# Second attention of a two-layer model: heads in eight sets of two, a new key order, and group 0's operands loaded in pieces

### What does this kernel compute?

```python
B, S, D = x.shape            # 2, 2048, 128
H = N_HEADS                  # 16
hd = D // H                  # 8
q = (x @ Wq.T).reshape(B, S, H, hd).transpose(0, 2, 1, 3)
k = (x @ Wk.T).reshape(B, S, H, hd).transpose(0, 2, 1, 3)
v = (x @ Wv.T).reshape(B, S, H, hd).transpose(0, 2, 1, 3)
scores = jnp.einsum('bhcd,bhsd->bhcs', qi, k) * scale
scores = jnp.where(mask, scores, jnp.finfo(scores.dtype).min)
p = jax.nn.softmax(scores, axis=-1)
out = jnp.einsum('bhcs,bhsd->bhcd', p, v)
x = x + out @ Wo.T
```

### Which lines change?

- The unit of the second attention is two heads: eight sets of ten items in place of four groups of ten. Each item has one first-pass unit, one unit of second scores, one exponential and one multiplication by values, and the second pass still follows 16 items behind the first.
- The exponentials go to six buffers of two heads in place of three of four. The maxima are negated, split, turned and stored once for each set.
- Within a block of 128 tokens the keys are ordered by their remainder by four; centering writes that order, and the causal masks made on the host follow it.
- The core's own tokens of the residual are no longer picked by TensorE (four matmuls a chunk) and copied by ScalarE; GpSimd picks them by multiplications and additions between the sets.
- Group 0 is loaded in three pieces (chunks 0 and 1, chunk 2, chunk 3), each right after its chunks are stored; groups 1 to 3 are loaded whole after it. Before, three quarters of groups 0 to 2 were loaded ahead of the last chunk's store.
- The steps of normalizing and projecting a chunk are cut into nine phases with their own order.

```diff
-        PTE = [V2, V3, hh[:, 0:4, :]]
+        PICKED_WQ = FUSE[:, 0, :].rearrange("p (j n) -> p j n", j=STEP)
+        XPICK = [SQ[:, x, :] for x in range(2)]
+        PTE = [r[:, x:x + 2, :] for r in (V2, V3, hh[:, 0:4, :]) for x in (0, 2)]
...
-        TOTAL = NG * ITEMS
+        SETS = HEADS // SH2
+        TOTAL = SETS * ITEMS
         LAG = 16
-
-        def units_at(at):
-
-            return [(kind, at, hp) for kind, hp in (("S", 0), ("F", 1), ("S", 1), ("F", 0))
-                    if (LAG <= at < TOTAL + LAG if kind == "S" else at < TOTAL)]
-
-
-        UNITS = [u for at in range(TOTAL + LAG) for u in units_at(at)]
+        SETS_IN_GROUP = GH // SH2
+
+
+        UNITS = [(kind, at) for at in range(TOTAL + LAG) for kind in ("S", "F")
+                 if (LAG <= at if kind == "S" else at < TOTAL)]
         UNIT_NO = {u: m for m, u in enumerate(UNITS)}
 
...
-            kind, at, hp = UNITS[m]
-            return ("exp2", 2 * (at - LAG) + hp + 1) if kind == "S" else ("max1", 2 * at + 2 - hp)
+            kind, at = UNITS[m]
+            return ("exp2", at - LAG + 1) if kind == "S" else ("max1", at + 1)
...
+        def place_of(at):
+
+            u, n = divmod(at, ITEMS)
+            return u, u // SETS_IN_GROUP, SH2 * (u % SETS_IN_GROUP), n
...
+        def load_piece(queue, g, c0, c1, arrived, key_parts, query_parts):
+
+            parts_stored(queue, c1)
+            load_keys(queue, g, key_parts, c0, c1, arrived)
+            load_queries(queue, g, query_parts, c0, c1, arrived)
+
+        PIECES = [(0, 2, "stacks_in0"), (2, 3, "stacks_next0"), (3, 4, "stacks_last0")]
 
...
-        CHUNK_AT = [G + 1, G + 2, G + 3, G + 7]
-        PHASES = ("mean", "var", "spread", "project", "rest")
-        LAST_STEP = CHUNK_AT[NC - 1] + len(PHASES)
+        PHASES = ("mean", "center", "var", "eps", "spread", "norm", "project", "rest", "low")
+        CHUNK_STEPS = [(1, 2, 3, 4, 4, 5, 5, 6, 6),
+                       (2, 3, 4, 5, 5, 6, 6, 7, 7),
+                       (3, 4, 5, 6, 6, 7, 7, 8, 8),
+                       (6, 6, 7, 7, 8, 8, 9, 10, 10)]
+        LAST_STEP = G + CHUNK_STEPS[NC - 1][-1] + 1
...
-            for c in range(EARLY):
-                store_chunk(c)
-            parts_stored(sp, EARLY)
-            for g in range(NG - 1):
-                load_keys(sp, g, [0, 1], 0, EARLY, f"stacks_in{g}")
-                load_queries(sp, g, [0], 0, EARLY, f"stacks_in{g}")
-            store_chunk(NC - 1)
-            parts_stored(sp, NC)
-            for g in range(NG - 1):
-                load_keys(sp, g, [0, 1], EARLY, NC, f"stacks_late{g}")
-                load_queries(sp, g, [0], EARLY, NC, f"stacks_late{g}")
+
+            for c0, c1, arrived in PIECES:
+                for c in range(c0, c1):
+                    store_chunk(c)
+                load_piece(sp, 0, c0, c1, arrived, [0, 1], [0])
             ones(NG - 1)
-            load_keys(sp, NG - 1, [0, 1], 0, NC, f"stacks_in{NG - 1}")
-            load_queries(sp, NG - 1, [0], 0, NC, f"stacks_in{NG - 1}")
-
-            def max_rows(g):
-
-                sp.wait_ge(s["neg_copied"], g + 1)
-                for h in range(GH):
+            for g in range(1, NG):
+                load_piece(sp, g, 0, NC, f"stacks_in{g}", [0, 1], [0])
+
...
+            def keep_own(j):
+
+                own_x = XR[:, :].rearrange("p (i j) -> p j i", j=STEP)[:, j]
+                turns = [XPICK[1], XRO]
+                now, so_far = turns[j % 2], turns[1 - j % 2]
+                if j == 0:
+                    pool.tensor_scalar(now, own_x, own[:, 0:1], None, ALU.mult).then_inc(s["own_kept"], 1)
+                else:
+                    pool.tensor_scalar(XPICK[0], own_x, own[:, j:j + 1], None, ALU.mult).then_inc(s["own_kept"], 1)
+                    pool.wait_ge(s["own_kept"], 2 * j)
+                    pool.tensor_tensor(now, XPICK[0], so_far, ALU.add).then_inc(s["own_kept"], 1)
...
-                    act.activation(XRO[:, c * P:(c + 1) * P], PB[7][:, P:2 * P], ACT.Copy).then_inc(s["own_kept"], 1)
...
-                if i >= 3:
-                    act.wait_ge(s["pv2"], i - 2)
-                for hp in range(2):
-                    act.wait_ge(s["score2"], 2 * i + hp + 1)
-                    act.activation(PTE[i % 3][:, 2 * hp:2 * hp + 2, 0:width],
-                                   pair_of(("S", i + LAG, hp))[:, :].rearrange("p (h n) -> p h n", h=2)[:, :, 0:width],
-                                   ACT.Exp, scale=float(HD) ** -0.5).then_inc(s["exp2"], 1)
+                if i >= len(PTE):
+                    act.wait_ge(s["pv2"], i - len(PTE) + 1)
+                act.wait_ge(s["score2"], i + 1)
+                act.activation(PTE[i % len(PTE)][:, :, 0:width],
+                               pair_of(("S", i + LAG))[:, :].rearrange("p (h n) -> p h n", h=2)[:, :, 0:width],
+                               ACT.Exp, scale=float(HD) ** -0.5).then_inc(s["exp2"], 1)
 
...
-                    dve.tensor_tensor(chunk(XC, c), chunk(XR, c), PB[0], ALU.subtract).then_inc(s["centered"], 1)
-                c = chunk_in(st, "var")
+                    dve.tensor_tensor(turned_tokens(chunk(XC, c)), tokens_of(chunk(XR, c)), tokens_of(PB[0]), ALU.subtract)\
...
+                dve.tensor_reduce(mxp[:, :, qt, kc], pair_of(("F", at))[:, :].rearrange("p (h n) -> p h n", h=2), AX.X, ALU.max)\
                    .then_inc(s["max1"], 1)
...
-                        pe.matmul(PB[7][:, 0:P], PICKED_WQ[:, j, :], chunk(XC, c)[:, j::STEP], start=(j == 0), stop=(j == STEP - 1))
-                    for j in range(STEP):
-                        m = pe.matmul(PB[7][:, P:2 * P], PICKED_ID[:, j, :], chunk(XR, c)[:, j::STEP],
+                        m = pe.matmul(PB[7][:, 0:P], PICKED_WQ[:, j, :],
+                                      chunk(XC, c).rearrange("p (b j i) -> p j b i", b=NBLK, j=STEP)[:, j],
                                       start=(j == 0), stop=(j == STEP - 1))
...
             def second_values(i):
 
-                g, n = divmod(i, ITEMS)
-                pe.wait_ge(s["exp2"], 2 * i + 2)
+                u, g, h0, n = place_of(i)
+                pe.wait_ge(s["exp2"], i + 1)
                 if i == 0:
                     pe.wait_ge(s["o_zero"], 1)
-                if n == 0:
+                if h0 == 0 and n == 0:
                     pe.wait_ge(s["vgroup"], g + 1)
                     if g:
                         pe.wait_ge(s["o_copied"], g)
                 for kt, at, width in places(n)[0]:
-                    for h in range(GH):
+                    for x in range(SH2):
+                        h = h0 + x
                         m = pe.matmul(PB[4][32 * h:32 * h + 9, columns(kt):OWN], VG[g][:, h, kt, :],
-                                      PTE[i % 3][:, h, at:at + width],
+                                      PTE[i % len(PTE)][:, x, at:at + width],
                                       start=(n == 0), stop=(n == ITEMS - 1), skip_group_check=True)
                 m.then_inc(s["pv2"], 1)
...
-            for at in range(TOTAL + LAG + 4):
+            for at in range(TOTAL + LAG + 5):
                 i = at - LAG
                 if 0 <= i < TOTAL:
-                    second_scores(i, 0)
+                    second_scores(i)
                 if at < TOTAL:
-                    first_pass(at, 1)
-                if 0 <= i < TOTAL:
-                    second_scores(i, 1)
+                    first_pass(at)
                 if 1 <= i <= TOTAL:
                     second_values(i - 1)
-                if at < TOTAL:
-                    first_pass(at, 0)
-                if group_end(at - 3) is not None:
-                    turn_max(group_end(at - 3))
-                if group_end(i - 3) is not None:
-                    turn_o(group_end(i - 3))
+                if set_end(at - 3) is not None:
+                    turn_max(set_end(at - 3))
+                if group_end(i - 4) is not None:
+                    turn_o(group_end(i - 4))
```

More of the change, by code:

```diff
@@ L125, in build_program @@
         GH = 4
+        SH2 = 2
         NG = HEADS // GH
@@ L137, in build_program @@
         mxw = sb("mxw", [P, 4 * DH])
[L138 to L145, removed]
+        mxp = mxw[:, 0:SH2 * OB * OB].rearrange("p (h q k) -> p h q k", h=SH2, q=OB)
+        mxa = sb("mxa", [P, SH2 * OB])
+        nneg = sb("nneg", [P, SH2 * OB])
+        nhi = sb("nhi", [P, SH2 * OB], bf16)
+        nmid = sb("nmid", [P, SH2 * OB], bf16)
+        nparts = wA[:, 3, 0:PARTS * SH2 * OB].rearrange("p (h a n) -> p h a n", h=SH2, a=PARTS)
+        nrest = wA[:, 3, 64:64 + SH2 * OB]
+        nT = hh[0:PARTS * SH2 * OB, 4, 0:P].bitcast(bf16).rearrange("p (a n) -> p a n", a=2)
         o_inv = sb("o_inv", [P, 16])
@@ L219, in build_program @@
             "stacks_in3",
-            "stacks_late0",
-            "stacks_late1",
-            "stacks_late2",
+            "stacks_next0",
+            "stacks_last0",
             "neg_rows0",
@@ L387, in released_by, with set_end @@
                 return None, 0
```

(163 more changed lines are left out.)

28 lines of the change are left out of this document (11 added, 17 removed).

### What does the profiler show before the change?

One profiled execution on the slowest core, in us unless ns is written; L12 is line 12 of the kernel. 1 busy time (PEld: TensorE's weight loads), 2 busy tenths in 40 slices (PEclk: granted clock), 3 DMA queues, 4 the chain that ended last, 5 costly groups with the idle time before them and its releaser, 6 DMA issues.

```text
span 2037.1 us, 64662 instructions; the slowest of 8 cores (1999.8 to 2037.1 us)
## 1 busy us (share of the span) xinstructions
PE 1943.9 (95%) x27166; PEld 1201.5 (59%) x27166; DVE 1616.5 (79%) x2286; ACT 1398.7 (69%) x2197; POOL 1282.8 (63%) x569
## 2 busy tenths in 40 slices
PE   7789999999999999999999999999999997879989
PEld 4345666666666666666666666666666655623444
DVE  5798778898888998889888899888999874276413
ACT  2355667887787888888888877888887775105643
POOL 1697666777777877778877778777778751010000
PEclk9898888999999999999999999999999998779989
DMA  3033242333433334433334333343233332261110
GB/s 100 8 73 81 53 121 61 88 88 76 100 96 76 81 76 99 97 77 79 93 83 120 76 71 86 74 122 76 71 81 81 83 70 49 58 115 42 53 43 5
DMA packets 102512, 157.04 MB, mean 77 GB/s; under 512 B 51669, under 2 KB 69054, under 8 KB 101830
## 3 DMA queue, kind: packets, MB, share of 16 engines
q1 hardware_dynamic: 99958, 150.55, 30.6%
q10 hardware_dynamic: 2268, 2.36, 0.6%
HBM read 44.37 MB, written 3.03 MB: 23 GB/s over the span
## 4 chain that ended last, share of the span: by engine, by line
PE 87%; DVE 4%; issue 3%; POOL 2%; DMA 2%; ACT 1%; SPq 0%; ACTq 0%; DVEq 0%; POOLq 0%
PE D L1616 17%; PE D L1573 9%; PE D L1642 8%; PE D L1580 8%; PE D L1599 7%; PE D L1550 6%; PE D L1628 5%; PE D L1468 5%; PE D L1481 4%; PE D L1517 3%; PE D L1788 2%; DVE mxw L1308 2%; PE D L1769 2%; PE D L1588 1%; PE D L1402 1%
## 5 line engine op out<-in xcount | busy, mean ns | idle before, releaser
L757 POOL TENSOR_TENSOR rn<-ss,mhalf 128x33 f32<-128x33 f32 (+2 forms) x102 | 552.1, 5413 | 161.3 <-DVE ss L1116 153.0
L891 ACT ACTIVATE VBUF<-D 128x512 f32<-128x512 f32 x384 | 229.5, 598 | 250.3 <-PE D L1616 247.1
L1616 PE MATMUL D<-WB,XN 128*64 128x512 f32 x1536 | 381.2, 618 | 0.0
L761 POOL TENSOR_TENSOR hh<-hh,rr 128x1024 f32<-128x1024 f32 x96 | 182.6, 1903 | 179.6 <-DVE rr L1169 179.6
L843 ACT ACT_TABLE_LOAD x185 | 237.4, 1283 | 4.0 <-PEq L1961 0.7
L1164 DVE TENSOR_REDUCE rs<-hh 128x16 f32<-128x1024 f32 x96 | 117.1, 1220 | 147.7 <-ACT hh L933 147.7
L1231 DVE TENSOR_TENSOR TOK<-D,wA 128x1024 f32<-128x1024 f32 x192 | 233.2, 1214 | 0.0
L1599 PEld LDWEIGHTS D<-kTb,qTb 64*32 64x32 f32 x12288 | 134.6, 106 | 159.5 <-issue 152.4
L1114 DVE TENSOR_REDUCE ss<-TOK 128x32 f32<-128x2048 f32 x96 | 218.5, 2276 | 0.0
L1573 PE MATMUL D<-WB,XN 128*128 128x512 f32 x384 | 197.2, 637 | 6.4 <-DVE TOK L1231 5.6
L1642 PE MATMUL D<-VBUF,PTb 128*32 128x128 f32 x6144 | 190.9, 277 | 0.0
(11 more groups left out here) (240 smaller groups left out, 3687.1 us busy)
## 6 DMA issues: line engine op xcount, KB each, us to landing
VBUF<-VBUF SPq DMA_DIRECT2D x756, 128.0 KB, 2.4
TAB<-tabs_dram SPq DMA_DIRECT2D x96, 128.0 KB
FUSE<-watt_dram SPq DMA_DIRECT2D x24, 256.0 KB, 4.2
WB<-watt_dram SPq DMA_DIRECT2D x12, 512.0 KB, 5.8
hh<-XL SPq DMA_DIRECT2D x64, 32.0 KB
WB<-ew_dram SPq DMA_DIRECT2D x1, 2048.0 KB
VBUF<-ew_dram SPq DMA_DIRECT2D x1, 2048.0 KB
w<-W_dram SPq DMA_DIRECT2D x6, 341.0 KB, 5.7
```

The source lines that it names most:

```text
L757: pool.tensor_tensor(rn[:, st % 2, lo:hi], ss[:, st % 2, lo:hi], mhalf[:, lo:hi], ALU.pow).then_inc(s["powed"], 1)
L891: act.activation(VW[g % 2][:, x, b * CH:(b + 1) * CH], PB[6 + b], ACT.Copy).then_inc(s["v_copied"], 1)
L1616: m = pe.matmul(PB[6 + b][64 * h:64 * h + 64, :], blk_cols(XN, n, 0, 64 * x, 64), WVO[l % 2][:, h, 4 * b:4 * b + 4, :], start=True, stop=True)
```

### How fast was the old version?

| | |
|---|---|
| Median of three runs | 2029.12 us |
| Profiled execution, its own time | 2038.86 us |
| Its span, slowest core (all cores) | 2037.1 us (1999.8 to 2037.1) |
| TensorE busy | 1943.9 us (95%) |
| VectorE, ScalarE, GpSimd busy | 1616.5, 1398.7, 1282.8 us |
| First matmul of the first pass starts | 1787.33 us |
| First matmul of the second scores starts | 1831.41 us |
| Last matmuls of the values start | 1949.48 us |
| Last instruction ends | 2034.6 us (2033.89 and 0.69) |

### What was predicted before the run?

The prediction took TensorE to set the pace in the second attention. A start 16 us sooner and a second pass 42 us longer gave +26 us, less 4 us for hidden work: 2051 us, range 2032 to 2068.

### Faster or slower?

Change in run time: +1.6%.

The change made the kernel slower, by 1 to 2%. It took 2063.72 us (median of four runs) where the kernel before took 2027.26 us, and the ratio is 1.0162 with a 95% interval of 1.0107 to 1.0217. One execution of the changed kernel is left out of this ratio (2282.45 us, with a granted clock of 0.84 on cores 4 to 7), and in the experiments further down, where cores 0 to 3 showed a granted clock of 0.92 or less in every execution, those of the kernel before too, cores 4 to 7 (about 0.97) are compared.

A forecast was written before the change was run, and what follows sets the result against it.

The forecast's parts named there:

- main cause: Second attention's values: two heads at a time idle half the array; an old item grows from 3.4 to about 4.2 us.
- the terms around the start of the second scores: Ahead of the second scores: group 0's last piece some 12 us sooner, rows of maxima waiting 8 us; start 1815, not 1831.
- The second pass: Second attention: 64 overlapped units about 136 us, 16 left over about 24, together 160 us where 118 us passed before.
- the pace already before: Second attention: TensorE sets the pace at 3.39 us per item; VectorE's two maxima of 1.24 us fit inside.
- The 4 us taken off for work that hides in gaps: Whole kernel: 4 us subtracted from the +26 us sum for work that hides in the gaps.
- The early part of the gain: Last chunk: store and load about 7 us for both, 1.84 us of matmuls gone; group 0's last piece some 12 us sooner.
- the wait for the rows of maxima behind the loads: Before the second scores: rows of maxima queue behind the loads of groups 1 to 3, a wait put at 8 us.
- the 16 us that the start was to gain: Start of the second scores: near 1815 instead of 1831 us, entering the sum as -16 us.
- The rival, values bound by the issue of their instructions: Second attention: two-head values take half as long, second pass about 122 us, kernel 2017 us, faster; no separate chance given.

### Why the prediction came out as it did

The forecast was a slower kernel, 2051 us with a range of 2032 to 2068 us, and it took 2063.72 us against 2027.26 us. It lost its time because it multiplies the exponentials of two heads at a time by the values, which takes as long as four heads did: the same values instructions took 73.34 us in place of 37.70 us. The direction and this main cause held; the terms around the start of the second scores were mis-sized, and they cancelled only in part. Times of a start are counted here from the last block of the local layers, and means are of cores 4 to 7 in the profiled executions.

- **The main cause: values of two heads use half the array.** The prediction said that the values matmuls of four heads run side by side and that two heads at a time would leave half of the array idle at the same price per step. The trace and two kernels show it. The 512 values instructions took 37.70 us before and 73.34 us after, with the same count and shapes. Issuing the values of the kernel before in pairs of heads, and nothing else, took them to 72.76 us and cost 29 us (2040.3 against 2011.7 us). Giving each head of the changed kernel two column groups, one for the even queries and one for the odd ones, brought them to 47.68 us and the second pass from 156.1 to 134.8 us.

  The Trainium skill, on the page TensorEngine Tiling (Array Packing), section Theoretical Speedup, gives up to four times the speed where a dimension of the operands is 32 or smaller. The trace agrees for four heads, 0.92 us against 3.43 us for four full matmuls of the same width. It shows the other side for two heads, 0.86 us for half the work.
- **The second pass: 160 us forecast from 118 us, 156 us measured.** The 64 units of two heads that overlap with the first pass took 130.6 us on core 6 (136 forecast) and the 16 behind them 24.9 us (24 forecast). TensorE set the pace of the changed kernel: in the first of these stretches it was busy 130.60 of 130.60 us. The forecast had it as the pace already before, with VectorE's maxima inside, and this was not quite so: it was busy 80.34 of 85.90 us, and VectorE's 1.24 us stood on the chain of waits. The 4 us taken off for work that hides in gaps stand against gaps of 5.6 us.
- **The early part of the gain was larger than forecast, and came from another place.** The last piece of group 0 was to come 12 us sooner, because its store and load would take about 7 us in place of 17 us, and four matmuls, 1.84 us together, would go. It came 17 us sooner on core 6 and 22 us sooner in the mean (83.9 against 105.6 us). But the store and the load took 4.31 and 7.57 us on core 6, together 12 us, not 7, where they had taken 11.25 and 5.33 us. Most of the gain, 13 of the 17 us, lies ahead of the store, which was issued at 69.7 us in place of 82.4 us. How much of that is the new order of the steps of a chunk and how much the matmuls that went was not tried. Behind the arrival the forecast held but for the wait of the next step: without that wait the second scores came 11 us after it on core 6, where 12 us were forecast in place of 24 us.
- **The most mis-sized step: the wait for the rows of maxima behind the loads, put at 8 us, took 26.43 us on core 6.** TensorE stood still for it for 19.2 to 26.5 us on cores 4 to 7, 22 us in the mean. That these rows would queue behind the loads of groups 1 to 3 was in the forecast; its size was a guess with no load rate behind it. In the kernel before, the rows were issued 19 us after the last load (1825.52 and 1806.63 us on core 7), with most of groups 0 to 2 loaded ahead of it; in the changed kernel 12 us after it (1789.96 and 1778.36 us on core 6), with three whole groups issued in the last 17 us. With groups 2 and 3 issued behind the rows, the wait was 9.34 us on core 6 and the second scores started 12 us sooner in the mean. What the 9.34 us are made of was not tried. So of the 16 us that the start was to gain, 4 us were left on core 6 and 12 us in the mean of cores 4 to 7 (117.3 against 129.4 us).

  The Trainium skill, on the page DMA: Bandwidth & Descriptors, section Queues, rings and completion order, says that each DMA engine consumes a queue's descriptors in ring order and takes turns between queues. The two waits, 26.43 and 9.34 us, agree with the ring order; no run here separates the turns between queues.
- **The rival, values bound by the issue of their instructions, with 2017 us,** does not describe this kernel: eight instructions took 0.86 us where sixteen had taken 0.88 us.

The sum of the stages in the mean of cores 4 to 7 is -12 us before the second scores, +38 us in the second pass and less than 1 us behind it, +26 us in the two profiled executions, where +22 us was forecast. On core 6, the slowest of the changed kernel, it is -4, +37 and +1 us, 34 us; its wait for the rows was the longest of the four. The timed ratio gives 22 to 44 us for the slowest core. Why the cores differ was not explained. The two losses account for the change being slower: with the even and odd queries side by side and the rows of maxima issued ahead of groups 2 and 3, the changed kernel took 2007.5 us where the kernel before took 2011.7 us.

### What carries over to other kernels?

The small matmuls here were fast because four ran side by side in separate column groups, and a step of two cost what a step of four did (0.86 and 0.88 us). Before dividing such work into smaller units, look up whether the busy time of their line is far below count times mean duration; here 512 instructions of about 0.4 us each, some 200 us, were busy for 37.70 us. Then divide so that every column group stays filled, if need be by splitting one operand's columns, as the even and odd queries here (47.68 us in place of 73.34 us).

A small transfer that the next stage waits for should be issued ahead of large loads that are needed later (9.34 us in place of 26.43 us here), and its queue should be read from the timeline. A change that brings the transfer's issue closer to those loads can give back in this wait what it gained ahead of it.

### What did the runs show of the hardware that was not expected?

Splitting each values matmul in two, 1024 instructions with every second query and half the width, cost 47.68 us where the 512 of the kernel before took 37.70 us: about 10 us for 512 more instructions, by this estimate some 20 ns each, with operands read and PSUM written at a stride of two. Whether the number of instructions or the stride costs it was not tried. And two transfers of 3 KB, which with two of three groups issued behind them landed after 9.34 us, took 26.43 us behind the loads of all three.
